# A small decoder on eight cores: third projection ahead of the first values, and the layers' feed-forward norm spread by transposes of stride-zero columns

## The chip, the cores and the metric

One Trainium2 chip, eight cores, all running the same program on their own element of the batch; no core talks to another. The metric is the device time in microseconds (us) of the slowest core.

## What is computed

The reference takes x (8 x 128 tokens x 128 features) and a context of the same shape. Three things are added to x in turn: eight blocks of a feature-wise attention with a small network, one gated cross attention, and six layers of local attention with a gated network. Only the last is touched here:

```python
def ffn_layer(x, g, bln, W1, b1, W2, b2):
    mu = x.mean(-1, keepdims=True)
    var = ((x - mu) ** 2).mean(-1, keepdims=True)
    xn = (x - mu) / jnp.sqrt(var + 1e-05) * g + bln
    hg = xn @ W1 + b1
    a, gate = jnp.split(hg, 2, -1)
    return a * jax.nn.gelu(gate, approximate=False) @ W2 + b2
for i in range(DEPTH):                      # 6 layers, 16 heads of 64, windows of 32
    x = attn_layer(shift_tokens(x), Wqkv[i], q_scale[i], k_scale[i], Wo[i]) + x
    x = ffn_layer(shift_tokens(x), ln_g[i], ln_b[i], W1[i], b1[i], W2[i], b2[i]) + x
```

In `attn_layer` queries and keys are scaled to length one, rotated, and compared within a band of 33 tokens; values and output projection are one product. All of it is float32.

## The kernel before

Each engine runs a program written out by hand, and semaphores order the engines against each other. There is no planner: an engine does its instructions in the order in which they stand, and a wait holds everything behind it on that engine. A core holds its 128 tokens whole; `x` stands turned, features on partitions and tokens along the free axis (`xs`), so that a projection is one matmul with `xs` or a weight as the stationary operand.

A layer takes the 16 heads in four groups, t = 0 to 3. The first group's keys and queries are projected on their own (`first_keys` into bank 1, `first_queries` into bank 4), the others in one matmul of 512 columns each (`queries_keys(l, t)`, into bank (t + 1) mod 2). `values(l, t)` multiplies `xs` with weights `wvo`, in which value and output projection are already one. ScalarE squares queries and keys, VectorE sums the squares (`norms`) and rotates (`first_norms_and_rotation`, `rotate`), GpSimd adds the rotated halves and scales the keys, TensorE turns them (`turn_qk`), and one engine copies them back to SBUF (`qkt`). Then TensorE puts the band's mask into PSUM (`masks`) and adds the products (`scores`), VectorE takes the maxima and makes the offsets, ScalarE the exponentials (`exps`), TensorE turns the weights and multiplies them with the values (`weigh`).

The waits that matter here: `queries_keys(l, 2)` writes bank 1, in which the first keys lie, so it waits for the two rotations of them on VectorE (`ab_ready`, "k0", line 910). `masks(l, 2)` reuses the banks of the first scores and waits for their exponentials. `scores(l, 2)` waits for VectorE's copy of the third queries and keys (line 933).

After the last `weigh` comes the network. ScalarE and VectorE copy the result, shifted by a token in half of the features, to `xms`; TensorE turns it (`x_ps`, bank 1), VectorE takes mean and variance per token (`bn_stats`, `bn_aggr` into `mv`), GpSimd raises the variance to the power -1/2 (`ln_r`, line 1016), VectorE scales (`xn`, line 761), TensorE turns back (`turn_norm`, line 268) and VectorE multiplies with the norm's scale and adds its bias, now one number per partition (`xnf`, line 767). Six matmuls of line 568 project: three halves of the gate for ScalarE's gelu with bias `par3`, three of the other half, which VectorE adds a bias to and multiplies (line 994); three more go down again.

`keep_clock(n, bank)` (line 274) are n matmuls of 512 columns whose result nobody reads; they stand where TensorE waits.

Of the kernel before, what the change touches and what calls it, by code (L numbers as in the profile page):

```python
# [37 lines left out]
FILL_BACK, FILL_CTX, FILL_QF, FILL_LF, FILL_DD, FILL_CT, FILL_GN = 3, 5, 1, 4, 9, 1, 5  # L38
FILL_XMS, FILL_LN3, FILL_XNF, FILL_UU, FILL_XS = 2, 7, 1, 1, 2

# [48 lines left out]
KQ_BANKS = [1, 4]  # L89
X_BANK = 1  # L90
SLOTS = 2

# [19 lines left out]
def ln_layer(n):  # L112
    return LN_LOC + 1 + n
# [20 lines left out]
def program(nc, A):  # L134
    ctx = ExitStack()
    with ctx:
        def sb(name, shape, dt=F32):
            return ctx.enter_context(nc.sbuf_tensor(name, shape, dt))
# [31 lines left out]
        ln_r = sb("ln_r", [128, 1])  # L170
        xn = sb("xn", [128, D])

        w1 = sb("w1", [128, BLOCKS, W1_COLS])
# [81 lines left out]
        def at(kind, item, l):  # L255

            own = [i for i, engine in MAKERS[kind].items() if engine == MAKERS[kind][item]]
            return by(kind, item), (2 if kind == "ab_ready" else 1) * (len(own) * l + own.index(item) + 1)  # L260
# [3 lines left out]
        def _(pe):  # L264
# [184 lines left out]
            def masks(l, t):  # L449

                if t == 0:
                    pe.wait_ge(*at("ab_ready", "q0", l))
                if t == 1:
                    pe.wait_ge(*at("v_sb", 1, l))
                    pe.wait_ge(*at("v_sb", 2, l))
                if t >= 2:
                    pe.wait_ge(*at("exp_sb", t - 2, l))
                for b in S_BANKS[t % 2]:
                    pe.matmul(ps[b][:, 0:256].rearrange("p (j k) -> p j k", j=2), ident_h[:, :],
                              winmask_h[:, :].unsqueeze(1).to_broadcast([128, 2, 128]), start=True, stop=False,  # L460
                              skip_group_check=True)
# [36 lines left out]
            def weigh(l, t, first=0, heads=4, part=None):  # L498
# [5 lines left out]
                m.then_inc(by("av_ps", t if part is None else part), 1)  # L504

            def layer(l):
                w = w3[l % SLOTS]
# [4 lines left out]
                first_queries(l)  # L512
                queries_keys(l, 1)
                values(l, 0)
                queries_keys(l, 2)
                values(l, 1)
# [37 lines left out]
                keep_clock(FILL_LN3, 4)  # L554
                turn_norm(ln_layer(l))

                last = l == LAYERS - 1
                pe.wait_ge(sem("xmid_ready"), l + 1)
                if last:
                    pe.matmul(ps[0][:, 0:D], xmid[:, :], ident, start=True, stop=False)  # L560
                    pe.matmul(ps[0][:, 0:D], ones_row[:, :], rows[:, R_B2:R_B2 + D], start=False, stop=False)
                else:
                    pe.matmul(ps[0][:, 0:S], ident, xmid[:, :], start=True, stop=False)
                keep_clock(FILL_XNF, X_BANK)
                pe.wait_ge(sem("xnf_ready"), l + 1)
# [19 lines left out]
        def _(act):  # L585
# [115 lines left out]
            def layer(l):  # L701
# [5 lines left out]
                inverse_norms(l, 0, K_HEADS, "k0")  # L707
                fetch_v(l, 0)
                logs(l, 0, Q_HEADS, "q0")
                squares(l, 2)  # L710
                inverse_norms(l, 0, Q_HEADS, "q0")
                fetch_v(l, 1)
                fetch_qk(l, 0)
# [19 lines left out]
                act.activation(xms[0:64, :], ps[0][0:64, 0:S], ACT.Copy).then_inc(sem("xms_lo"), 1)  # L733
                act.preload_act_table_set(GELU_SET)
                for c, ((o, m), b) in enumerate(zip(DI_CHUNKS, (2, 3, 4))):
                    act.wait_ge(sem("g3_ps"), 3 * l + c + 1)
                    act.activation(gl3[0:m, c, :], ps[b][0:m, 0:S], ACT.Gelu,
                                   bias=par3[0:m, l, Q_BG + c:Q_BG + c + 1]).then_inc(sem("gl_sb"), 1)
                if l < LAYERS - 1:
# [11 lines left out]
        def _(dve):  # L751
            st = Steps(dve, sem("dve_step"))

            def layer_norm(ln, src):

                own = stats[LN_EPS[ln]]
                st.mark(dve.bn_stats(own[:, 0:6], src))
                st.settle()
                dve.bn_aggr(mv[:, :], own[:, :]).then_inc(sem("ln_v_ready"), 1)  # L759
                dve.wait_ge(sem("ln_rstd"), ln + 1)  # L760
                dve.tensor_scalar(xn[:, :], src, mv[:, 0:1], ln_r[:, 0:1], ALU.subtract, ALU.mult)\  # L761
                    .then_inc(sem("xn_ready"), 1)
# [197 lines left out]
            def layer(l):  # L960
# [27 lines left out]
                dve.wait_ge(sem("x_ps"), l + 1)  # L988
                layer_norm(ln_layer(l), ps[X_BANK][:, 0:D])
                turned_norm(ln_layer(l), xnf[:, :], p[:, Q_G:Q_G + 1], p[:, Q_B:Q_B + 1], sem("xnf_ready"))  # L990
                for c, ((o, m), b) in enumerate(zip(DI_CHUNKS, (6, 7, 5))):
                    dve.wait_ge(sem("a3_ps"), 3 * l + c + 1)
                    dve.wait_ge(sem("gl_sb"), 3 * l + c + 1)
                    dve.scalar_tensor_tensor(out=uu3[0:m, c, :], in0=ps[b][0:m, 0:S], scalar=p[0:m, Q_BA + c:Q_BA + c + 1],
                                             in1=gl3[0:m, c, :], op0=ALU.add, op1=ALU.mult).then_inc(sem("uu_ready"), 1)
# [164 lines left out]
```

## Time and profile before

| | |
|---|---|
| three runs | 312.84, 312.95, 313.05 us; median 312.95 |
| the profiled execution | 313.03 us, span of its slowest core 311.2 us |
| busy, share of the span | TensorE 90%, weight loads 59%, VectorE 58%, ScalarE 56%, GpSimd 25% |
| chain that ended last | TensorE 64%, VectorE 22%, issue 6%, ScalarE 4%, GpSimd 2% |
| eight blocks and cross attention | to about 128 us |
| six layers | from about 129 us, a start every 30.4 us |

The span runs from the first to the last instruction of a core; 1.8 us of the execution lie around it. A busy TensorE says little, as the fill matmuls count too. The chain says which engine's work was waited for at each moment, and the timeline when each group of instructions started. A TensorE group's last instruction ends later than its successor starts, because matmuls are pipelined: the rhythm is read from start to start.

### The profile page before, as it was taken

What the parts mean: (1) busy time and instruction counts of PE and PEld (TensorE: products, weight loads), DVE (VectorE), ACT (ScalarE), POOL (GpSimd) and SP (SyncE); (2) the same over time, 40 slices, a digit from 0 to 9 for tenths busy, and PEclk for the clock granted to TensorE, in tenths of its full rate; (3) what the DMA queues carried; (4) which work ended last, traced back from release to release, by engine and by line L of the source; (5) the groups of instructions that cost most, each with busy time, mean ns of one, the idle gap of its engine ahead of it and who ended that gap; (6) DMA issues with size and microseconds to landing.
All of it is one profiled execution on the core that took longest, in us unless ns stands there. A gap on an engine that the chain in (4) does not pass through costs nothing.

```text
span 311.2 us, 4704 instructions; the slowest of 8 cores (310.2 to 311.2 us)
## 1 busy us (share of the span) xinstructions
PE 281.0 (90%) x1640; PEld 183.7 (59%) x1640; DVE 180.4 (58%) x520; ACT 174.6 (56%) x495; POOL 77.6 (25%) x131
## 2 busy tenths in 40 slices
PE   2998887988879888999999999999999999999896
PEld 1565454655657644447765775587549755965574
DVE  2434535335354335698368827883787388647963
ACT  1243432556657531268467846694668467855782
POOL 1010120101201010373035304520551055105510
PEclk9999999999999999888888888888888888888899
DMA  6999950031333000000032004100500050000000
GB/s 116 298 336 367 323 199 2 1 109 35 127 137 135 3 0 0 0 0 3 1 122 86 0 2 155 50 2 1 197 11 0 0 207 0 1 2 0 0 3 8
DMA packets 4633, 23.65 MB, mean 76 GB/s; under 512 B 897, under 2 KB 1793, under 8 KB 3073
## 3 DMA queue, kind: packets, MB, share of 16 engines
q1 hardware_dynamic: 4610, 23.36, 22.1%
q8 instruction: 13, 0.21, 0.3%
q14 instruction: 10, 0.08, 0.1%
HBM read 23.29 MB, written 0.07 MB: 75 GB/s over the span
## 4 chain that ended last, share of the span: by engine, by line
PE 64%; DVE 22%; issue 6%; ACT 4%; POOL 2%; DMA 1%; SPq 0%; POOLq 0%; DVEq 0%
PE ps L274 11%; PE ps L502 7%; PE ps L425 6%; PE ps L468 4%; PE ps L435 4%; PE ps L568 3%; DVE mx L923 3%; PE ps L333 3%; PE ps L483 3%; PE ps L338 2%; DVE wf L901 2%; DVE off L926 2%; PE ps L268 2%; PE ps L445 2%; PE ps L282 2%
## 5 line engine op out<-in xcount | busy, mean ns | idle before, releaser
L274 PE MATMUL ps<-ident_h 128*128 128x512 bf16 x223 | 64.9, 415 | 0.2 <-ACT wvo L593 0.2
L1016 POOL TENSOR_TENSOR ln_r<-mv,minus_half 128x1 f32<-128x1 f32 x25 | 13.8, 553 | 145.3 <-DVE mv L759 145.3
L274 PEld LDWEIGHTS ps<-ident_h 128*128 128x128 bf16 x223 | 21.8, 106 | 20.9 <-issue 8.0
L1051 POOL TENSOR_TENSOR wf<-wf 128x512 f32<-128x512 f32 (+1 forms) x30 | 31.6, 1053 | 5.2 <-DVE wf L910 2.6
L435 PE MATMUL ps<-wvo,xs 128*128 128x512 f32 x48 | 29.6, 702 | 0.0
L502 PE MATMUL ps<-pt,w 128*128 128x128 f32 x192 | 28.6, 305 | 0.0
L502 PEld LDWEIGHTS ps<-pt,w 128*128 128x128 f32 x192 | 26.5, 218 | 0.4
L901 DVE TENSOR_TENSOR wf<-ps,tabs 128x512 f32<-128x512 f32 x36 | 23.0, 678 | 0.0
L923 DVE TENSOR_REDUCE mx<-ps 128x2 f32<-128x256 f32 x48 | 18.0, 417 | 7.8 <-PE ps L468 7.3
L468 PEld LDWEIGHTS ps<-qkt 64*128 64x128 f32 x192 | 14.5, 214 | 12.5 <-ACT qkt L671 9.5
L425 PE MATMUL ps<-w,xs 128*128 128x512 f32 x36 | 21.6, 687 | 0.0
L794 DVE TENSOR_TENSOR yy<-act,ps 128x128 f32<-128x128 f32 x16 | 4.6, 288 | 28.8 <-ACT act L610 21.1
L468 PE MATMUL ps<-qkt 64*128 64x128 f32 x192 | 19.6, 330 | 1.5 <-DVE qkt L933 0.4
L664 ACT ACTIVATE w<-ps 128x512 f32<-128x512 f32 x24 | 14.4, 600 | 11.3 <-PE ps L435 11.3
L607 ACT ACTIVATE hh<-ps,par 128x128 f32<-128x128 f32 x32 | 9.1, 368 | 18.9 <-PE ps L333 18.9
L445 PE MATMUL ps<-cst,wf 128*128 128x128 f32 x96 | 17.1, 308 | 1.6 <-POOL wf L1057 1.6
L268 PE MATMUL ps<-cst,xn 128*128 128x128 f32 x25 | 8.5, 339 | 10.3 <-DVE xn L761 5.6
L1057 POOL TENSOR_TENSOR wf<-wf,inv 128x256 f32<-128x256 f32 x24 | 14.7, 613 | 12.3 <-ACT inv L660 11.8
L445 PEld LDWEIGHTS ps<-cst,wf 128*128 128x128 f32 x96 | 12.2, 153 | 8.0 <-issue 4.0
L268 PEld LDWEIGHTS ps<-cst,xn 128*128 128x128 f32 x25 | 3.5, 141 | 21.5 <-DVE xn L761 16.9
L1046 POOL TENSOR_SCALAR ss<-ss 128x4 f32<-128x4 f32 (+1 forms) x24 | 5.6, 233 | 40.2 <-DVE ss L908 36.0
L599 ACT ACTIVATE ekq<-ps,minus_one 128x128 f32<-128x128 f32 x16 | 5.1, 364 | 17.6 <-PE ps L316 17.6
(189 smaller groups left out, 584.2 us busy)
## 6 DMA issues: line engine op xcount, KB each, us to landing
w<-in_w_dram SPq DMA_DIRECT2D x6, 1557.0 KB, 7.9
wf<-in_wf_dram SPq DMA_DIRECT2D x6, 1024.0 KB, 5.9
w<-in_w_dram SPq DMA_DIRECT2D x7, 768.0 KB, 15.5
w<-in_w_dram SPq DMA_DIRECT2D x1, 576.0 KB, 6.6
qks<-in_qk_scale_dram SPq DMA_DIRECT2D x1, 384.0 KB, 19.8
cst<-in_consts_dram SPq DMA_DIRECT2D x1, 320.0 KB, 7.1
w<-in_w_dram SPq DMA_DIRECT2D x1, 192.0 KB, 4.4
tok<-in_x_dram SPq DMA_DIRECT2D x1, 64.0 KB, 2.0
```

What stands on the lines that cost most here:

```text
L268: pe.transpose(ps[5][:, 0:S], xn[:, :], ident).then_inc(sem("xnt_ps"), 1)
L274: pe.matmul(ps[bank][:, :].rearrange("p (h t) -> p h t", h=4), ident_h[:, :], ident_h[:, :].unsqueeze(1).to_broadcast([128, 4, 128]), star ...
L425: pe.matmul(ps[(t + 1) % 2][:, :], xs[:, :], w3[l % SLOTS][:, W_QK + 512 * t:W_QK + 512 * t + 512], start=True, stop=True).then_inc(by("qk ...
L435: pe.matmul(ps[V_BANKS[t]][:, :], xs[:, :], wvo[:, l, 4 * t:4 * t + 4, :].rearrange("p h f -> p (h f)"), start=True, stop=True).then_inc(b ...
L445: m = pe.transpose(ps[2 + t % 2][:, 128 * i:128 * i + 128], a3[t][:, 2 * i:2 * i + 2, :].rearrange("p a e -> p (a e)"), ident)
L468: m = pe.matmul(ps[S_BANKS[t % 2][p]][:, S * j:S * j + S], qkt[t % 2][f, j, :], qkt[t % 2][f, 2 + j, :], start=False, stop=True, skip_grou ...
L502: m = pe.matmul(ps[0][:, 0:S], v3[:, 4 * t + h, :], pt3[t % 2][:, h, :], start=False, stop=(t == QUADS - 1 and h == 3))
L664: act.activation(v3[:, 4 * t:4 * t + 4, :], ps[V_BANKS[t]][:, :].rearrange("p (h f) -> p h f", h=4), ACT.Copy)\
L901: dve.tensor_tensor(dst[t][:, :, :].rearrange("p (c h) e -> p c h e", c=2), bank, tabs[:, l, i, :, :].unsqueeze(2).to_broadcast([128, 2, 4 ...
L923: st.mark(dve.tensor_reduce(mx3[t][:, p, :], scores, AX.X, ALU.max))
L1051: pool.tensor_tensor(a, a, b[:, :, ::-1, :], ALU.add).then_inc(by("added", of), 1)
L1057: pool.tensor_tensor(a3[t][:, K_HEADS, :], a3[t][:, K_HEADS, :], inv3[t][:, K_HEADS].unsqueeze(2).to_broadcast([128, 4, DH]), ALU.mult)\
```

## The change

Three edits, all in the six layers.

First, `queries_keys(l, 2)` goes ahead of `values(l, 0)` on TensorE; on ScalarE the copy of the first values (`fetch_v(l, 0)`) goes behind the squares and inverse norms of that projection's time.

Second, the norm's bias no longer goes through the projection with the rest. Since the projection is linear, W1 times the bias is a vector of its own: `w1_columns` makes it by six matmuls of one column each, which TensorE runs ahead of the masks of the third scores, into columns 384 to 389 of bank 5. VectorE adds the projection's bias (`cols3`), and ScalarE and VectorE use `cols3` where they used `par3`.

Third, the norm. The tokens are normalised where they stand turned: the mean and the power -1/2, one number per partition, are each spread over all partitions by a transpose whose stationary operand is that column read 128 times (stride zero). VectorE subtracts the mean from `xms` (`xc3`) and multiplies with the scale and the spread power in one operation. The old scaling, the transpose of its result and the step with the bias are gone; the fill ahead of them is 2 matmuls in place of 7, and the residual's product stands between the two new transposes.

```diff
-FILL_XMS, FILL_LN3, FILL_XNF, FILL_UU, FILL_XS = 2, 7, 1, 1, 2
+FILL_XMS, FILL_LN3, FILL_XNF, FILL_UU, FILL_XS = 2, 2, 1, 1, 2
...
+                if t == 2:
+                    w1_columns(l)
...
+            def w1_columns(l):
+                for c in range(6):
+                    o = W_G3 + (DI if c >= 3 else 0) + 128 * (c % 3)
+                    m = pe.matmul(ps[C_BANK][:, C_COLS + c:C_COLS + c + 1], w3[l % SLOTS][:, o:o + 128], par3[:, l, Q_B:Q_B + 1],
+                                  start=True, stop=True, skip_group_check=True)
+                m.then_inc(sem("cols3_ps"), 1)
...
+                queries_keys(l, 2)
                 values(l, 0)
-                queries_keys(l, 2)
                 values(l, 1)
...
-                turn_norm(ln_layer(l))
+                pe.wait_ge(sem("ln_v_ready"), ln_layer(l) + 1)
+                pe.transpose(ps[X_BANK][:, C_MEAN:C_MEAN + S], mv[:, 0:1].to_broadcast([128, 128]), ident)\
+                    .then_inc(sem("mean_ps"), 1)
...
-                keep_clock(FILL_XNF, X_BANK)
+                pe.wait_ge(sem("ln_rstd"), ln_layer(l) + 1)
+                pe.transpose(ps[6][:, 0:S], ln_r[:, 0:1].to_broadcast([128, 128]), ident).then_inc(sem("r_ps"), 1)
...
+                keep_clock(FILL_XNF, 4)
...
-                fetch_v(l, 0)
                 logs(l, 0, Q_HEADS, "q0")
                 squares(l, 2)
                 inverse_norms(l, 0, Q_HEADS, "q0")
+                fetch_v(l, 0)
...
+                act.wait_ge(sem("cols3_ready"), l + 1)
...
-                                   bias=par3[0:m, l, Q_BG + c:Q_BG + c + 1]).then_inc(sem("gl_sb"), 1)
+                                   bias=cols3[0:m, 3 + c:4 + c]).then_inc(sem("gl_sb"), 1)
...
-                layer_norm(ln_layer(l), ps[X_BANK][:, 0:D])
-                turned_norm(ln_layer(l), xnf[:, :], p[:, Q_G:Q_G + 1], p[:, Q_B:Q_B + 1], sem("xnf_ready"))
+                moments(ln_layer(l), ps[X_BANK][:, 0:D])
+                dve.wait_ge(sem("cols3_ps"), l + 1)
+                dve.tensor_tensor(cols3[:, :], ps[C_BANK][:, C_COLS:C_COLS + 6], p[:, Q_BA:Q_BA + 6], ALU.add).then_inc(sem("cols3_ready"), 1)
+                dve.wait_ge(sem("mean_ps"), l + 1)
+                st.mark(dve.tensor_tensor(xc3[:, :], xms[:, :], ps[X_BANK][:, C_MEAN:C_MEAN + S], ALU.subtract))
+                dve.wait_ge(sem("r_ps"), l + 1)
+                st.settle()
+                dve.scalar_tensor_tensor(out=xnf[:, :], in0=xc3[:, :], scalar=p[:, Q_G:Q_G + 1], in1=ps[6][:, 0:S],
+                                         op0=ALU.mult, op1=ALU.mult).then_inc(sem("xnf_ready"), 1)
...
-                    dve.scalar_tensor_tensor(out=uu3[0:m, c, :], in0=ps[b][0:m, 0:S], scalar=p[0:m, Q_BA + c:Q_BA + c + 1],
+                    dve.scalar_tensor_tensor(out=uu3[0:m, c, :], in0=ps[b][0:m, 0:S], scalar=cols3[0:m, c:c + 1],
                                              in1=gl3[0:m, c, :], op0=ALU.add, op1=ALU.mult).then_inc(sem("uu_ready"), 1)
```

`moments` is the first half of `layer_norm`: `bn_stats` and `bn_aggr`. The order on the engines follows the code. A row is a line, an operation, written from read tiles, the shape, and the semaphores it waits for; the line numbers after the change are the new file's. On TensorE at a layer's start, before (`wvo` marks the values, `w_0` with 512 columns the projections):

```order
L425 MATMUL ps<-w_0,xs 128x512 [waits xa_ready]
L435 MATMUL ps<-wvo,xs 128x512
L425 MATMUL ps<-w_0,xs 128x512 [waits ab_ready_dve]
L435 MATMUL ps<-wvo,xs 128x512
L459 MATMUL ps<-winmask_h,ident_h 128x256 [waits ab_ready_dve]
```

and after:

```order
L429 MATMUL ps<-w_0,xs 128x512 [waits xa_ready]
L429 MATMUL ps<-w_0,xs 128x512 [waits ab_ready_dve]
L439 MATMUL ps<-wvo,xs 128x512 x2
L465 MATMUL ps<-winmask_h,ident_h 128x256 [waits ab_ready_dve]
L465 MATMUL ps<-winmask_h,ident_h 128x256
```

The first values have moved behind the projection that waits for VectorE. On TensorE around the third scores (`qkt`), before:

```order
L445 MATMUL ps<-cst,wf 128x128 x3
L435 MATMUL ps<-wvo,xs 128x512 [waits ab_ready_dve]
L459 MATMUL ps<-winmask_h,ident_h 128x256 [waits exp_sb_act]
L459 MATMUL ps<-winmask_h,ident_h 128x256
L468 MATMUL ps<-qkt 128x128 [waits qkt_sb_dve]
```

and after (`par` is the norm's bias, a column of `par3`):

```order
L439 MATMUL ps<-wvo,xs 128x512 [waits ab_ready_dve]
L517 MATMUL ps<-par,w_0 128x1 [waits exp_sb_act]
L517 MATMUL ps<-par,w_0 128x1 x5
L465 MATMUL ps<-winmask_h,ident_h 128x256 x2
L474 MATMUL ps<-qkt 128x128 [waits qkt_sb_dve]
```

Six products of one column stand between the last values and the masks, and the wait for the exponentials has moved onto the first of them. On VectorE in the norm, before:

```order
L757 BN_STATS stats<-ps 128x6 [waits x_ps]
L759 BN_AGGR mv<-stats 128x2 [waits dve_step]
L761 TENSOR_SCALAR xn<-ps,mv,ln_r 128x128 [waits ln_rstd]
L767 TENSOR_SCALAR xnf<-ps,par 128x128 [waits xnt_ps]
L994 SCALAR_TENSOR_TENSOR w<-ps,par,w 128x128 [waits gl_sb,a3_ps] x2
```

and after:

```order
L778 BN_STATS stats<-ps 128x6 [waits x_ps]
L780 BN_AGGR mv<-stats 128x2 [waits dve_step]
L1015 TENSOR_TENSOR cols<-ps,par 128x6 [waits cols3_ps]
L1017 TENSOR_TENSOR xc<-xms,ps 128x128 [waits mean_ps]
L1020 SCALAR_TENSOR_TENSOR xnf<-xc,par,ps 128x128 [waits dve_step,r_ps]
L1026 SCALAR_TENSOR_TENSOR w<-ps,cols,w 128x128 [waits gl_sb,a3_ps,cols3_ready]
```

The step that waited for GpSimd's power is gone; the last operation waits for the power's transpose instead, and the subtraction for the mean's.

## Rows read from the trace of the kernel before

**Rows 1.** Stretches: us, busy PE, PEld, DVE, ACT, POOL, granted clock, DMA, GB/s.

```profile
124.00:126.00 2.00, 2.00 (x6) 0.58 (x5) 1.30 (x10) 0.00 (x0) 1.01 (x1) 0.50 0.00 0
...
158.00:189.00 31.00, 30.27 (x163) 19.83 (x160) 21.05 (x53) 20.59 (x66) 10.04 (x15) 0.81 0.14 52
...
292.00:298.00 6.00, 5.52 (x43) 3.97 (x44) 5.35 (x16) 5.19 (x24) 2.92 (x3) 1.00 0.01 1
```

**Rows 2.** Chain of waits, one middle layer: start us, us, what.

```profile
196.44 0.78 PE ps L468 x8
...
202.26 0.69 DVE qkt L933
...
203.00 0.83 PE ps L468 x8
...
210.47 2.15 PE ps L502 x16
```

**Rows 3.** Timeline, layer starts: start us, us, engine, line, operation, tiles, count.

```profile
130.68 0.75 DVE L910 TENSOR_TENSOR wf<-ps,tabs 128x256 f32<-128x256 f32 x2
...
130.85 1.02 PE L435 MATMUL ps<-wvo,xs 128*128 128x512 f32 x2
...
189.09 0.79 PE L410 MATMUL ps<-w,xs 128*128 128x256 f32 x2
...
189.70 0.70 PE L414 MATMUL ps<-w,xs 128*128 128x256 f32 x2
...
190.23 1.23 PE L425 MATMUL ps<-w,xs 128*128 128x512 f32 x2
...
190.67 0.75 DVE L910 TENSOR_TENSOR wf<-ps,tabs 128x256 f32<-128x256 f32 x2
...
191.28 1.23 PE L435 MATMUL ps<-wvo,xs 128*128 128x512 f32 x2
...
219.49 0.78 PE L410 MATMUL ps<-w,xs 128*128 128x256 f32 x2
```

**Rows 4.** Timeline, TensorE around the third scores, a middle and the last layer.

```profile
202.43 0.44 PE L459 MATMUL ps<-winmask_h,ident_h 128*128 128x256 bf16 x2
...
293.32 0.38 PE L459 MATMUL ps<-winmask_h,ident_h 128*128 128x256 bf16 x2
...
294.14 0.71 PE L468 MATMUL ps<-qkt 64*128 64x128 f32 x8 [0.43 <-DVE qkt L933]
```

**Rows 5.** Timeline, matmuls of few columns; and L435's weight loads, ns min/median/max.

```profile
112.19 0.39 PE L364 MATMUL ps<-gates,ctx_feat 128*128 128x8 f32 x2
...
112.66 1.24 PE L274 MATMUL ps<-ident_h 128*128 128x512 bf16 x5
...
122.29 1.08 PE L398 MATMUL ps<-ctx_tok,ct 128*128 128x32 f32 x8 [0.47 <-ACT ct L635]
...
123.20 1.00 PE L274 MATMUL ps<-ident_h 128*128 128x512 bf16 x3
...
L435 PEld LDWEIGHTS ps<-wvo,xs x48: 190/223/224, 130.4 to 292.5; 128*128 128x128 f32 x48
```

**Rows 6.** Timeline, norm of a middle layer; and L994's VectorE durations.

```profile
213.79 0.20 DVE L759 BATCH_NORM_AGGREGATE mv<-stats 128x2 f32<-128x9 f32 x1
...
214.06 0.57 POOL L1016 TENSOR_TENSOR ln_r<-mv,minus_half 128x1 f32<-128x1 f32 x1 [7.97 <-DVE mv L759]
...
214.67 0.41 DVE L761 TENSOR_SCALAR xn<-ps,mv,ln_r 128x128 f32<-128x128 f32 x1 [0.68 <-POOL ln_r L1016]
...
215.13 0.35 PE L268 MATMUL ps<-cst,xn 128*128 128x128 f32 x1
...
215.53 0.41 DVE L767 TENSOR_SCALAR xnf<-ps,par 128x128 f32<-128x128 f32 x1 [0.45 <-PE ps L268]
...
215.99 1.63 PEld L568 LDWEIGHTS ps<-xnf,w 128*128 128x128 f32 x12 [0.43 <-DVE xnf L767]
...
L994 DVE SCALAR_TENSOR_TENSOR w<-ps,par,w x18: 338/351/352, 156.6 to 308.0; 128x128 f32<-128x128 f32 x12, 85x128 f32<-85x128 f32 x6
```

More of the change, by code:

```diff
@@ L90 @@
 X_BANK = 1
+C_BANK, C_COLS, C_MEAN = 5, 384, 128
 SLOTS = 2
@@ L171, in program @@
         xn = sb("xn", [128, D])
+        xc3 = sb("xc3", [128, S])
+        cols3 = sb("cols3", [128, 6])
         w1 = sb("w1", [128, BLOCKS, W1_COLS])
@@ L560, in layer @@
                     pe.matmul(ps[0][:, 0:D], xmid[:, :], ident, start=True, stop=False)
-                    pe.matmul(ps[0][:, 0:D], ones_row[:, :], rows[:, R_B2:R_B2 + D], start=False, stop=False)
                 else:
                     pe.matmul(ps[0][:, 0:S], ident, xmid[:, :], start=True, stop=False)
-                keep_clock(FILL_XNF, X_BANK)
+                pe.wait_ge(sem("ln_rstd"), ln_layer(l) + 1)
+                pe.transpose(ps[6][:, 0:S], ln_r[:, 0:1].to_broadcast([128, 128]), ident).then_inc(sem("r_ps"), 1)
+                if last:
+                    pe.matmul(ps[0][:, 0:D], ones_row[:, :], rows[:, R_B2:R_B2 + D], start=False, stop=False)
+                keep_clock(FILL_XNF, 4)
                 pe.wait_ge(sem("xnf_ready"), l + 1)
@@ L752, in _, with moments @@
             st = Steps(dve, sem("dve_step"))
-            def layer_norm(ln, src):
+            def moments(ln, src):
                 own = stats[LN_EPS[ln]]
@@ L759, in layer_norm @@
                 dve.bn_aggr(mv[:, :], own[:, :]).then_inc(sem("ln_v_ready"), 1)
+            def layer_norm(ln, src):
+                moments(ln, src)
                 dve.wait_ge(sem("ln_rstd"), ln + 1)
@@ L988, in layer @@
                 dve.wait_ge(sem("x_ps"), l + 1)
-                layer_norm(ln_layer(l), ps[X_BANK][:, 0:D])
-                turned_norm(ln_layer(l), xnf[:, :], p[:, Q_G:Q_G + 1], p[:, Q_B:Q_B + 1], sem("xnf_ready"))
+                moments(ln_layer(l), ps[X_BANK][:, 0:D])
[7 more added lines that the diff above has]
+                                         op0=ALU.mult, op1=ALU.mult).then_inc(sem("xnf_ready"), 1)
+                dve.wait_ge(sem("cols3_ready"), l + 1)
                 for c, ((o, m), b) in enumerate(zip(DI_CHUNKS, (6, 7, 5))):
```

## The prediction, made before the changed kernel ran

> **What bounds the kernel now.** I read the granted clock by stretch first [rows 1], because nearly everything here is TensorE time. Through a whole layer (158 to 189 us) this core is granted 0.81 of full speed, between its two levels, 1.2 and 2.4 GHz; from about 292 us, inside the last layer, it is 1.00 again. Prices of TensorE work taken at 1.00 must therefore be raised for five layers.
>
> Then the chain of waits through one layer, 187.5 to 219 us [rows 2]. The layers start 30.4 us apart (189.09 and 219.49) [rows 3] and their chains read alike. The reader is to see three parts. From the first projection up to the first scores (ending 197.22) every piece is TensorE with no gap, so anything that holds it there is paid in full. From there to 202.95 the chain lies on VectorE: maxima, offsets, sums and rotation, and the copy of the third queries and keys. From 203.00, the third scores, to the last weighted values (ending 212.62) it is TensorE again without a gap. So TensorE has room only between its own end of the masks before the third scores and 203.00. After 212.62 comes the feed-forward part: a string of single steps over VectorE, GpSimd and TensorE, in which each step's time counts.
>
> **Part one: the third projection ahead of the first values.** The same instructions in another order, so no busy time is added; the wait is the question. The third projection writes bank 1, which holds the first keys, and waits for VectorE's two rotations of them (L910). Before, the first values (0.53 us a pass, no wait) stood in front of it and covered that. In a middle layer the rotations end at 190.67 + 0.75 = 191.42; TensorE is ready for its next projection at 191.28 [rows 3]. From VectorE's end to TensorE's weight load takes 0.05 us elsewhere (215.94 to 215.99) [rows 6]. A first projection that starts after a stall takes 0.61 us to the next one (189.09 to 189.70) where one in a stream takes 0.53 (189.70 to 190.23), so the restart costs another 0.08. The third projection then comes as if started at 191.42 + 0.13 = 191.55 in place of 191.28, 0.27 us late, and with the 0.03 us between a weight load and its matmul 0.28 is my value. Queued behind the wait are the first and second values, the masks, the turning of the first queries and keys, the fourth projection and the first scores; the chain goes straight through them [rows 2], so the 0.28 us reaches VectorE's maxima. In the first layer TensorE still runs at 1.00 and is ready at 130.85, while the rotations end at 131.43 [rows 3]: 131.43 + 0.13 - 130.85 = 0.71. Sum 5 x 0.28 + 0.71 = **+2.1 us**. Lower bound 0, if the release comes just in time; a gain is excluded, since what the earlier projection feeds (its squares on ScalarE, its sums and rotation on VectorE) is finished while VectorE waits for the first scores anyway. ScalarE's copy of the first values goes later, but it is wanted only by the third values, five matmul groups on.
>
> **Part two: six column products before the masks of the third scores.** They compute W1 times the norm's bias, one column each. A float32 matmul goes in two passes, each with its own 128-column weight load, so 12 loads and 12 passes of one column. No row has one column; the nearest are passes of 32 and of 8. The eight passes of 32 columns at L398 take 0.91 us to the next start, 0.08 of it a restart: 0.104 us each at clock 1.00. The four passes of 8 columns from 112.19 to 112.66 take 0.118 each [rows 5]. Going from 32 to 8 columns saved nothing, so the weight load sets the pace. That load grows with the lower clock: 190 ns at the shortest, in the first layer at 1.00, 223 at the median [rows 5]. At 0.81 the two prices are 0.128 and 0.145; I take 0.133, near the row with the longer run of passes: 12 x 0.133 = 1.6 us. Bounds are 12 x 0.104 = 1.25, were the load not slowed at all, and 12 x 0.145 = 1.74.
>
> What hides them: the third values go before, the masks after. Before the change the masks start at 202.43, are through 0.26 us later and the scores start at 203.00 [rows 2, 4]. That room of 0.31 us, and the restart of 0.08 that falls away when TensorE no longer waits, make 0.39. Exposed: 1.6 - 0.39 = 1.2 us a layer (0.86 to 1.35). VectorE, ScalarE and GpSimd get no use out of their earlier ends, because the maxima, exponentials and turnings that follow all hang on these scores. In the last layer the clock is back at 1.00: 12 x 0.107 (between the two prices, near the first) = 1.3, and the room is 294.14 - 293.32 - 0.21 = 0.61 [rows 4], with the restart 0.68: 0.6 us. Sum 5 x 1.2 + 0.6 = **+6.6 us** (4.9 to 7.4).
>
> A rule bears on this. The trace shows the load slower at the lower clock (190 against 223 ns) [rows 5]. The Trainium skill, "TensorE: Matmul & The Clock Gate", section "LDWEIGHTS (loading the stationary operand)", gives a load as columns over 1.2, 107 ns for 128 columns, with no term for the granted clock; by that the 12 would be 1.28 us at either clock. It agrees with the 0.104 at clock 1.00 and not with the growth at 0.81, so the slower load stays in my sum and the constant one is a rival.
>
> **Part three: the norm.** Before, GpSimd's power ends at 214.06 + 0.57 = 214.63. Then follow VectorE's scaling (0.41, L761), the transpose (its start to VectorE's next start 0.40), VectorE's scale and bias (0.41, L767), and the projections load weights at 215.99 [rows 6]: 1.36 us after the power. After, the mean is spread while GpSimd works on the power: bn_aggr ends at 213.99, and a transpose at 214.04 gives VectorE its start at 214.44; the subtraction, at most the 0.41 us of L767, is over by 214.85. The power's result goes to TensorE at 214.67, as it went to VectorE; the transpose takes the same 0.40, VectorE starts at 215.07, later than 214.85, and one scalar_tensor_tensor with a column operand (0.35, like L994) [rows 6] ends at 215.42; the projections load at 215.47. Gain 0.52 us. The column sum of six numbers stands between bn_aggr and the subtraction, in the 0.4 us for which VectorE waits for the transpose anyway. Five fill matmuls fewer cost nothing by themselves, since TensorE waits there; kept, they would hold the mean's transpose back. The residual's product now goes between the two transposes and fits in the 0.6 us of the power. Stride-zero weights are no new price: L386 loads them already, among the ordinary loads. Sum 6 x 0.52 = **-3.1 us**. Bounds: -2.4, if the last VectorE operation takes the 0.41 of the old one and the two transposes in a row 0.06 more, and -3.4, if the transposes' share shrinks by 0.05 a layer.
>
> **Sum.** +2.1 + 6.6 - 3.1 = +5.6 us. The profiled execution had a span of 311.2 us and a time of 313.03, so 1.8 us lie around the span; its time is 0.08 above the median 312.95. Added to the median: **318.6 us**, 1.8% slower.
>
> **The rivals.**
> - Weight loads not slowed by the clock: 5 x (1.25 - 0.39) + 0.6 = 4.9 for part two, +3.9 in all, 316.9 us. For it: the 0.104 of the longest run of passes. Against: 190 and 223 ns. Chance 0.13. By the 107 ns of that page of the Trainium skill it would be 317.0.
> - The moved projection finds its bank free or its delay is taken up later: +3.5, 316.5 us. Against: 191.42 lies behind 191.28 and the chain has no gap. Chance 0.10.
> - The other side: one-column passes go much faster than any pass seen, the next weight load hidden behind the third values and the masks. With all twelve inside the 0.39 us of room, 2.1 - 3.1 = -1.0 us remain: 311.9 us. It decides at 0.049 us a pass, where part two is worth 1.0 us (5 x (0.59 - 0.39)); from 0.039 down the kernel is faster by over 0.6 us. It speaks for this that no row has one column; against it that 8 columns cost as much as 32. Chance 0.12 for passes so short, 0.08 of it for under 0.039.
> - The clock falls to its lower level: on this core it was 0.50 for 124 to 126 us [rows 1], after a stretch of waiting, transposes and 32-column passes; the change puts 12 tiny passes, and transposes for fills, into every layer. 2 us at 0.50 for 0.81 cost 2 x (1 - 0.50/0.81) = 0.8 us, six times: +4.6, 323.2 us. Against: TensorE waits in each layer before the change too, and the mean of a whole one is 0.81 [rows 1]. Chance 0.05.
>
> **How the numbers follow.** The forecast has 0.60; it runs from the rivals just under it to 2.1 + 7.4 - 2.4 = +7.1, 320.1 us. With the two rivals just under it, and 1 us for the place at which the clock returns to 1.00 (5.6 us of work moved from one side to the other is worth 0.19 of that), 315.0 to 321.0 should hold 8 in 10. A measurement of this kernel can tell about 0.2%, 0.6 us, from no change: faster 0.08, same 0.04, slower 0.88.
>
> **What would show it.** In the changed trace: a weight load of the third projection in a middle layer that starts behind L910's end, the next start 0.28 us late; twelve loads from the end of the third values on, 1.6 us to the masks, and third scores that wait for no VectorE copy; GpSimd's power to the projections' load in 0.84 us instead of 1.36; layers 31.4 us apart instead of 30.4. It is wrong if the twelve passes take under 0.6 us, if the third scores still wait for VectorE, or if a granted clock of 0.50 shows inside a layer.

## The result, and the profile after

| | before | after |
|---|---|---|
| median of four runs | 313.0 us (312.84 to 313.31) | 304.53 us (304.43 to 304.99) |
| the profiled execution, its span | 313.03, 311.2 us | 304.61, 302.8 us |
| a middle layer, start to start | 30.40 us | 28.62 us |

The ratio is 0.9731 [0.9714, 0.9748]: 2.7% faster, where 1.8% slower was forecast. In single executions of some kernels below a pair of cores or more is granted another clock than the rest, and the time is that of the slowest core; where that matters, the spread or the list of times is given.

The view of the cores, two of the kernel after (span and mean granted clock; all eight have 301.9 to 302.8 us and 0.994 to 1.000):

```profile
core 3: 302.4 us, clock 0.994
core 7: 302.8 us, clock 1.000
```

Before, the means were 0.898 to 0.904. The view by stretch says where that changed; columns as in [rows 1]. Kernel before:

```profile
132.00:133.00 1.00, 1.00 (x3) 0.38 (x2) 1.00 (x4) 0.89 (x3) 0.93 (x3) 1.00 0.00 0
133.00:134.00 1.00, 1.00 (x5) 0.30 (x4) 1.00 (x3) 0.75 (x3) 1.00 (x3) 0.83 0.00 0
140.00:290.00 150.00, 146.84 (x785) 97.87 (x785) 101.55 (x253) 99.14 (x314) 49.08 (x73) 0.81 0.12 44
292.00:294.00 2.00, 1.70 (x8) 0.85 (x8) 1.89 (x5) 1.39 (x9) 1.73 (x2) 0.99 0.00 0
```

Kernel after:

```profile
133.00:134.00 1.00, 1.00 (x4) 0.48 (x3) 1.00 (x3) 0.83 (x3) 1.00 (x3) 1.00 0.00 0
140.00:290.00 150.00, 138.31 (x888) 93.78 (x889) 108.39 (x275) 106.13 (x343) 53.26 (x79) 1.00 0.12 44
```

The granted clock is the third figure from the right. Before, it falls to 0.81 at 133 us, in the first layer's start, and is back at about 292 us. After, it does not fall on any core while the layers run: more instructions (888 matmuls for 785 in the same 150 us) take less TensorE time.

The timeline of the kernel after, first and second layer's start, then the third scores, the norm and the next two layers' starts (as [rows 3, 4, 6]):

```profile
130.13 1.02 PE L429 MATMUL ps<-w,xs 128*128 128x512 f32 x2
...
130.81 0.75 DVE L934 TENSOR_TENSOR wf<-ps,tabs 128x256 f32<-128x256 f32 x2
...
131.62 1.13 PE L429 MATMUL ps<-w,xs 128*128 128x512 f32 x2 [0.46 <-DVE wf L934]
...
159.43 0.75 DVE L934 TENSOR_TENSOR wf<-ps,tabs 128x256 f32<-128x256 f32 x2
...
160.23 1.13 PE L429 MATMUL ps<-w,xs 128*128 128x512 f32 x2 [0.30 <-DVE wf L934]
...
170.29 1.40 PE L517 MATMUL ps<-par,w 128*128 128x1 f32 x12
...
171.55 0.38 PE L465 MATMUL ps<-winmask_h,ident_h 128*128 128x256 bf16 x2
...
171.86 0.72 PE L474 MATMUL ps<-qkt 64*128 64x128 f32 x8
...
181.96 0.57 POOL L1048 TENSOR_TENSOR ln_r<-mv,minus_half 128x1 f32<-128x1 f32 x1 [7.11 <-DVE mv L780]
...
182.58 0.32 PE L581 MATMUL ps<-cst,ln_r 128*128 128x128 f32 x1
...
183.34 1.37 PEld L588 LDWEIGHTS ps<-xnf,w 128*128 128x128 f32 x12 [0.61 <-DVE xnf L1020]
...
186.58 0.67 PE L414 MATMUL ps<-w,xs 128*128 128x256 f32 x2
...
215.20 0.67 PE L414 MATMUL ps<-w,xs 128*128 128x256 f32 x2
```

The edits do what the prediction said, each in its place. The third projection waits for VectorE (0.46 us of idle TensorE in the first layer, 0.30 in the second). Twelve passes of one column take 171.55 - 170.29 = 1.26 us, and the third scores behind them wait for no copy. From the power's end (182.53) to the projections' load it is 0.81 us. The chain of waits now lists the columns where [rows 2] had VectorE's copy:

```profile
170.46 1.23 PE ps L517 x12
171.69 0.24 PE ps L465 x2
171.93 0.65 PE ps L474 x8
```

### The profile page after: what moved, and what is told of

The parts are those of the page before. It is cut to its first block, busy times and chain, and to the rows that moved or that the text cites. A ratio compares the mean times of both kernels' runs of the same rounds, so it can differ in the third digit from the quotient of the medians.

```text
span 302.8 us, 4818 instructions; the slowest of 8 cores (301.9 to 302.8 us)
## 1 busy us (share of the span) xinstructions
PE 262.9 (87%) x1688; PEld 173.8 (57%) x1688; DVE 179.7 (59%) x526; ACT 174.6 (58%) x495; POOL 77.5 (26%) x131
## 4 chain that ended last, share of the span: by engine, by line
PE 55%; DVE 16%; ACT 10%; POOL 8%; issue 8%; DMA 2%; SPq 0%; POOLq 0%; ACTq 0%; DVEq 0%
PE ps L508 6%; PE ps L278 6%; PE ps L439 5%; PE ps L429 4%; PE ps L449 3%; PE ps L337 3%; PE ps L489 3%; PE ps L342 2%; PE ps L474 2%; PE ps L517 2%; POOL wf L1083 2%; POOL ln_r L1048 2%; POOL wf L1089 2%; ACT L761 2%; PE ps L286 2%
## 5 line engine op out<-in xcount | busy, mean ns | idle before, releaser
L278 PE MATMUL ps<-ident_h 128*128 128x512 bf16 x193 | 53.8, 392 | 0.7 <-DVE gv L896 0.5
L278 PEld LDWEIGHTS ps<-ident_h 128*128 128x128 bf16 x193 | 18.1, 104 | 15.8 <-issue 2.8
L508 PE MATMUL ps<-pt,w 128*128 128x128 f32 x192 | 25.0, 278 | 0.0
L439 PE MATMUL ps<-wvo,xs 128*128 128x512 f32 x48 | 24.2, 606 | 0.0
L508 PEld LDWEIGHTS ps<-pt,w 128*128 128x128 f32 x192 | 22.8, 192 | 0.7
L429 PE MATMUL ps<-w,xs 128*128 128x512 f32 x36 | 19.0, 610 | 2.0 <-DVE wf L934 2.0
L449 PE MATMUL ps<-cst,wf 128*128 128x128 f32 x96 | 15.2, 281 | 4.2 <-POOL wf L1089 4.2
L474 PE MATMUL ps<-qkt 64*128 64x128 f32 x192 | 17.2, 297 | 0.9
L272 PE MATMUL ps<-cst,xn 128*128 128x128 f32 x19 | 6.4, 336 | 11.1 <-DVE xn L785 6.4
L950 DVE SCALAR_TENSOR_TENSOR off<-mx,inv 128x4 f32<-128x4 f32 x24 | 12.6, 525 | 2.6
```

The costliest lines, as they stand in the source:

```text
L278: pe.matmul(ps[bank][:, :].rearrange("p (h t) -> p h t", h=4), ident_h[:, :], ident_h[:, :].unsqueeze(1).to_broadcast([128, 4, 128]), star ...
L429: pe.matmul(ps[(t + 1) % 2][:, :], xs[:, :], w3[l % SLOTS][:, W_QK + 512 * t:W_QK + 512 * t + 512], start=True, stop=True).then_inc(by("qk ...
L439: pe.matmul(ps[V_BANKS[t]][:, :], xs[:, :], wvo[:, l, 4 * t:4 * t + 4, :].rearrange("p h f -> p (h f)"), start=True, stop=True).then_inc(b ...
L449: m = pe.transpose(ps[2 + t % 2][:, 128 * i:128 * i + 128], a3[t][:, 2 * i:2 * i + 2, :].rearrange("p a e -> p (a e)"), ident)
L474: m = pe.matmul(ps[S_BANKS[t % 2][p]][:, S * j:S * j + S], qkt[t % 2][f, j, :], qkt[t % 2][f, 2 + j, :], start=False, stop=True, skip_grou ...
L508: m = pe.matmul(ps[0][:, 0:S], v3[:, 4 * t + h, :], pt3[t % 2][:, h, :], start=False, stop=(t == QUADS - 1 and h == 3))
```

## The experiments

Two theories stood at first. A: the clock is spared by the first layer's start, where the wait now breaks TensorE's run of projections; the edits cost about what was forecast. B: the lighter work inside the layers (one-column passes, fewer fills, transposes) spares it. Each run stands beside runs of the kernel before on the same chip; those gave 312.8 to 312.9 us as median everywhere but for the last two experiments.

### One part at a time

`e1_reorder_only`: the kernel before with the first edit alone.

```diff
+                queries_keys(l, 2)
                 values(l, 0)
-                queries_keys(l, 2)
```

> The kernel before with the third projection ahead of the first values (and ScalarE's copy moved with it), nothing else. Theory A, the granted clock stays at 1.00 because TensorE waits about half a microsecond at the first layer's start, just where the clock fell to 0.81 before (133 us): clock 1.00 in all layers, about 304 us. Theory B, the clock is kept up by the lighter norm (five fill matmuls fewer a layer) and the column products, which come later in a layer: clock 0.81 from the first layer on, and 313.0 + 2.1 = 315 us, the cost that I forecast for this part.

Measured 303.01 us against 312.8, all cores at 0.994 to 1.000. The reorder alone brings the clock back, so B is not needed. Timeline of e1, two layer starts, 28.35 us apart:

```profile
185.93 0.67 PE L410 MATMUL ps<-w,xs 128*128 128x256 f32 x2
...
214.28 0.67 PE L410 MATMUL ps<-w,xs 128*128 128x256 f32 x2
```

`e2_norm_columns_only`: the kernel after with the old order.

```diff
-                queries_keys(l, 2)
                 values(l, 0)
+                queries_keys(l, 2)
```

> The changed kernel with the first values and the third projection in the old order. Theory A: the clock falls at 133 us as before, to 0.81, and the time is 313.0 + 6.6 - 3.1 = 316.5 us. Theory B: clock 1.00 throughout, 303 to 305 us.

Measured 317.38, 317.53, 318.13 and 328.12 us, median 317.83. In the profiled execution (318.13) the clock falls on all eight cores where it fell before; in the two shortest, four cores kept 0.994 to 1.000. Here the columns are seen at 0.81, 205.52 - 204.01 = 1.51 us (timeline of e2, TensorE):

```profile
190.67 0.78 PE L414 MATMUL ps<-w,xs 128*128 128x256 f32 x2
...
204.01 1.65 PE L517 MATMUL ps<-par,w 128*128 128x1 f32 x12
...
205.52 0.42 PE L465 MATMUL ps<-winmask_h,ident_h 128*128 128x256 bf16 x2
...
221.84 0.79 PE L414 MATMUL ps<-w,xs 128*128 128x256 f32 x2
```

B falls: lighter layers do not keep the clock, and at 0.81 norm and columns together cost 31.17 - 30.40 = 0.77 us a layer. One of e2's layers (222 to 254 us) was a us longer still: in it the clock fell to the lower level, 0.50, from about 238.5 to 242 us, behind columns that started at 235.17. Each of the eight cores did so once, 3.0 to 3.5 us after the start of the columns of one of its layers. That is most of the distance to 316.5, and it is the prediction's last rival, seen once a core and not in every layer.

`e3_columns_only`: the kernel before with the column products, their result unused.

```diff
+                if t == 2:
+                    w1_columns(l)
```

> The kernel before with the six column products a layer added at the same place, their result unused. Theory A: clock 0.81 as before, and the products cost 1.2 us a layer, 319.6 us. Theory B, if the tiny products are what spares the clock: 1.00 and 305 to 308 us.

Measured 321.69 us (320.06 to 322.09), 2 us more than expected. The layer's own step came as forecast: timeline of e3, three layer starts; the later two lie 31.67 us apart, 1.27 more than in [rows 3].

```profile
158.79 0.78 PE L412 MATMUL ps<-w,xs 128*128 128x256 f32 x2
...
191.49 0.78 PE L412 MATMUL ps<-w,xs 128*128 128x256 f32 x2
...
223.16 0.79 PE L412 MATMUL ps<-w,xs 128*128 128x256 f32 x2
```

The layer from 158.79 took 32.70 us, one more; its clock was below 0.81 (view by stretch of e3), 0.50 from about 175 to 178.5 us, again behind its columns:

```profile
160.00:190.00 30.00, 29.41 (x161) 20.33 (x160) 19.68 (x49) 18.66 (x62) 10.04 (x15) 0.78 0.12 47
```

This profile is of the shortest execution (320.06 us, 0.5 over the expectation); what made the others up to 2 us longer is not traced to a place. In eight of the nine executions some cores kept 1.00, and their spans were 302 to 304 us beside 317 to 320: the price of the clock within one execution.

`e4_two_fills`: the kernel before with 2 fill matmuls in place of 7.

```diff
-FILL_XMS, FILL_LN3, FILL_XNF, FILL_UU, FILL_XS = 2, 7, 1, 1, 2
+FILL_XMS, FILL_LN3, FILL_XNF, FILL_UU, FILL_XS = 2, 2, 1, 1, 2
```

> The kernel before with 2 in place of 7 fill matmuls ahead of the norm's transpose, nothing else. Theory A: the clock falls at 133 us as before, and the time stays within 0.3 us of 313.0. Theory B, if the fills' share of the load decides: clock 1.00 from somewhere in the layers on, and 304 to 308 us.

Measured 312.80, 313.68, 313.78 and 320.55 us, median 313.73; in the profile (313.68) the clock still falls at 133 us, so fewer fills spare nothing. The 0.9 us more is a miss: there only core 2 is longer than the rest (311.9 us against 310.1 to 310.5), and its clock falls to 0.50 from about 305.5 to 308.5 us, in the last layer's norm, behind a wait of 1.28 us where the five fills that are left out stood.

### Which layer, and is it the wait

`e5_reorder_first_layer` and `e6_reorder_later_layers`: the reorder in layer 0 alone, and in the others alone (on ScalarE likewise).

```diff
-                values(l, 0)
-                queries_keys(l, 2)
+                if l == 0:          # e6: if l > 0
+                    queries_keys(l, 2)
+                    values(l, 0)
+                else:
+                    values(l, 0)
+                    queries_keys(l, 2)
```

> The kernel before with the third projection ahead of the first values in the first layer alone; layers two to six as before. Theory A, the run of dense projections at the first layer's start is what trips the clock, and a wait there is enough: clock 1.00 to the end, and with no wait in five layers (0.46 us each) 300.5 to 301 us against 303.0 with the wait in all. Theory A2, each layer's dense start can trip it: the clock falls to 0.81 around the second layer's start (158 us) and the time is 308 to 312 us.

> The opposite: the old order in the first layer, the new one in layers two to six. Theory A: the clock falls at 133 us and stays at 0.81 for 160 us whatever follows; 313.0 + 5 x 0.28 = 314.4 us. Were the load over all layers what counts, the clock would come back earlier: below 308 us.

Measured 300.82 us, ratio 0.9613 [0.959, 0.9636], and 314.41 us, ratio 1.0047 [1.0029, 1.0065]. One layer of six makes the whole gain; in the other five the reorder is the small loss forecast. Timeline of e6, 30.66 us from layer to layer:

```profile
189.20 0.79 PE L410 MATMUL ps<-w,xs 128*128 128x256 f32 x2
...
219.86 0.79 PE L410 MATMUL ps<-w,xs 128*128 128x256 f32 x2
```

`e7_wait_first_layer`: the kernel before, nothing reordered, but the first values of layer 0 wait for the rotations too.

```diff
+                if l == 0:
+                    pe.wait_ge(*at("ab_ready", "k0", l))
                 values(l, 0)
```

> The kernel before in its old order, with one wait added: in the first layer the first values wait for VectorE's rotations of the first keys. This is the wait without the order. Theory A: clock 1.00 to the end and the time of the run with the first layer reordered, 300.5 to 301 us. If the order itself is what spares the clock, it falls at 133 us: 313.5 us.

Measured 300.52 us, ratio 0.9605 [0.9581, 0.9628]. Timeline of e7, TensorE: the wait, and two layer starts.

```profile
129.99 1.02 PE L425 MATMUL ps<-w,xs 128*128 128x512 f32 x2
...
131.47 1.13 PE L435 MATMUL ps<-wvo,xs 128*128 128x512 f32 x2 [0.46 <-DVE wf L912]
...
185.50 0.67 PE L410 MATMUL ps<-w,xs 128*128 128x256 f32 x2
...
213.43 0.67 PE L410 MATMUL ps<-w,xs 128*128 128x256 f32 x2
```

A wait of under half a us, added to one layer, takes 12 us away. The later layers are those of the kernel before at 1.00: 27.93 us for 30.40, so the clock is worth 2.47 us a layer, 12.4 in five.

`e8_no_columns`: the kernel after without the column products and with `par3` as the bias.

```diff
-                if t == 2:
-                    w1_columns(l)
...
-                                   bias=cols3[0:m, 3 + c:4 + c]).then_inc(sem("gl_sb"), 1)
+                                   bias=par3[0:m, l, Q_BG + c:Q_BG + c + 1]).then_inc(sem("gl_sb"), 1)
```

> The changed kernel without the six column products; the projections' biases are then those of the network alone, so the product of W1 with the norm's bias is left out. Clock 1.00. By the trace at that clock the norm's chain is 0.52 us shorter a layer than the old one (0.80 for 1.32 from the power to the projections), so 303.0 - 3.1 = 299.9 us, and the changed kernel's 304.5 minus that, 4.6 us, is the price of the products, 0.77 us a layer. If the products are hidden at the higher clock, 304 us.

Measured 299.59 us, ratio 0.9572 [0.9544, 0.96]. Timeline of e8, 27.84 us between layers, where the kernel after has 28.62 and e1 has 28.35: at 1.00 the columns cost 0.78 us a layer and the norm gains 0.51.

```profile
184.74 0.67 PE L414 MATMUL ps<-w,xs 128*128 128x256 f32 x2
...
212.58 0.67 PE L414 MATMUL ps<-w,xs 128*128 128x256 f32 x2
```

`e10_wait_norm_columns`: e2 with the wait of e7, that is, the change with its first edit replaced by one wait.

```diff
+                if l == 0:
+                    pe.wait_ge(*at("ab_ready", "k0", l))
                 values(l, 0)
                 queries_keys(l, 2)
```

> The old order with the wait in the first layer alone, and the new norm with its column products where the change has them. At clock 1.00 the parts should add: 300.5 (e7) - 3.1 (norm) + 4.7 (products) = 302.1 us, and layers 28.2 us apart. With a second gap in a layer that lets the clock fall to 0.50, 303 us or more.

Measured 302.54 us, ratio 0.9672 [0.9655, 0.9689]: 2 us under the change, since the later layers no longer pay for the reorder.

### What of the wait spares the clock

`e9_wait_filled`: e7, with three fill matmuls in the wait.

```diff
+                if l == 0:
+                    keep_clock(3, 3)
+                    pe.wait_ge(*at("ab_ready", "k0", l))
```

> The kernel before with the wait of the run e7 in the first layer, and three fill matmuls (0.64 us at clock 1.00) put into that wait, on a free bank. They end about when the wait does, so nothing else starts later than in e7. Theory A, what spares the clock is that TensorE stands still for half a microsecond there: with the fills it falls at 133 us again, 313 us. Rival, that it is the later start of the rest against the other engines: clock 1.00, 300.5 us.

`e12_projection_in_wait`: e7, with a second copy of the first values' product in the wait, into a bank that nobody reads.

```diff
+                if l == 0:
+                    pe.matmul(ps[3][:, :], xs[:, :], wvo[:, l, 0:4, :].rearrange("p h f -> p (h f)"), start=True, stop=True)
+                    pe.wait_ge(*at("ab_ready", "k0", l))
```

> The kernel before in its old order; in the first layer a second copy of the first values' projection goes to a free bank, so that TensorE streams real float32 data where e7 stood still and e9 had fills; everything behind it starts 0.86 us later than before. If it is the unbroken run of real projections that costs the clock: it falls at 133 us, 313 to 314 us. If it is where the rest then lies against the other engines: clock 1.00, 300.7 us.

Measured 300.9 us, ratio 0.9621 [0.9604, 0.9637], with fills, and 313.62 us, ratio 1.0028 [1.0017, 1.0038], with the product. The timeline of TensorE in the wait and the stretch that follows, in e9:

```profile
130.80 0.81 PE L274 MATMUL ps<-ident_h 128*128 128x512 bf16 x3
131.45 1.10 PE L435 MATMUL ps<-wvo,xs 128*128 128x512 f32 x2
...
131.50:134.20 2.70, 2.70 (x8) 1.17 (x8) 2.70 (x7) 1.73 (x6) 2.64 (x5) 1.00 0.00 0
```

and in e12:

```profile
130.34 1.02 PE L515 MATMUL ps<-wvo,xs 128*128 128x512 f32 x2
131.20 1.02 PE L435 MATMUL ps<-wvo,xs 128*128 128x512 f32 x2
...
131.50:134.20 2.70, 2.70 (x8) 1.09 (x7) 2.60 (x6) 1.38 (x4) 2.63 (x5) 0.90 0.00 0
133.00:140.00 7.00, 6.68 (x35) 3.52 (x33) 5.72 (x12) 4.71 (x15) 4.17 (x7) 0.81 0.01 2
```

TensorE is busy all through in both. So my first form of A, that it must stand still, falls: fills of the identity in the gap spare the clock, a float32 product of real data in it does not. Fills and product differ in data and in type, and no run separates the two. In e12's profiled execution, view of the cores, one pair kept its clock; the other six had 0.898 to 0.904 and 310.9 to 311.5 us:

```profile
core 2: 298.1 us, clock 1.000
core 3: 299.6 us, clock 1.000
```

`e13_fills_for_values`: the first values of layer 0 replaced by four fills, with no wait.

```diff
-                values(l, 0)
+                if l == 0:
+                    keep_clock(3, V_BANKS[0])
+                    ...                    # a fourth one, with the values' semaphore
+                else:
+                    values(l, 0)
```

> The kernel before with the first values of the first layer replaced by four fill matmuls of the same length (0.86 us) into the same bank; every later instruction keeps its place in time, and the first four heads' values of that layer are left out of what is computed. If the run of real projections costs the clock: 1.00 to the end, 300 to 300.5 us, without any wait. If the place against the other engines does: it falls at 133 us, 313 us.

Measured 300.29, 303.75, 306.56 and 313.30 us. Only the first is as expected. In the profile (303.75) no core falls at 133 us, but a pair does later; in the last a pair had means of 0.890 and 0.899, as low as in the kernel before, so that it may have fallen at 133 us. Core 0 of e13, view by stretch:

```profile
140.00:240.00 100.00, 92.39 (x588) 61.39 (x586) 71.64 (x183) 72.11 (x228) 32.64 (x49) 1.00 0.16 49
240.00:260.00 20.00, 19.28 (x106) 12.65 (x107) 17.48 (x41) 15.36 (x55) 9.47 (x14) 0.86 0.26 81
```

The later fall has the same place in its layer: on core 0 that layer's first keys start at 239.97 and the clock falls at about 244.7, behind the second values, where the kernel before has 129.06 and 133.1. So the load at the layers' start decides the fall in this profile, but a kernel that passes the first one can fall at a later one; why at that one, and on one pair only, is open.

### The columns elsewhere

`e11_columns_in_waits`: e10 with the columns in pairs, in place of the norm's fills.

```diff
-                keep_clock(FILL_XMS, 4)
+                w1_columns(l, 0, 2)
...
-                keep_clock(FILL_LN3, 4)
+                w1_columns(l, 2, 2)
...
-                keep_clock(FILL_XNF, 4)
+                w1_columns(l, 4, 2)
```

> As e10, but the six products stand in pairs where TensorE waits in the norm, in place of the fills there: two before the transpose of the layer's input, two before the mean's transpose, two after the power's; the sum with the bias comes behind the norm on VectorE. A pair takes 0.41 us at clock 1.00, as long as the two fills it replaces. If the waits hide them: 300.5 - 3.1 = 297.4 us, up to 298.0. If the fills' absence lets the clock fall to its lower level in the layers: above 300 us, with granted clocks under 0.99.

Measured 299.38, 300.14, 308.67, 312.47, 315.56 and 319.74 us: too spread for a price of the columns. Even the two best miss the expectation. In the profiled one of them (300.14) it is the second branch that came: five of the eight cores fall to 0.50 in the first layer's norm, 0.8 to 1.5 us after the last pair of columns starts, and core 3, the slowest, once more in the last layer's. In the others one or two pairs of cores run at means of 0.84 to 0.93; where they fell is not on record.

`e14_columns_before_second_masks`: e10 with the columns before `masks(l, 1)`, in bank 7, where TensorE waits for VectorE and ScalarE.

```diff
-                if t == 2:
-                    w1_columns(l)
...
                 turn_qk(l, 1)
+                pe.wait_ge(*at("v_sb", 1, l))
+                w1_columns(l)
                 masks(l, 1)
```

> The old order with the wait in the first layer, the new norm, and the six products moved ahead of the masks of the second scores, into bank 7, where TensorE waits for ScalarE and VectorE is late anyway (its maxima start 0.9 us after those scores). Hidden: 300.5 - 3.1 = 297.4 us, up to 297.9. Not hidden, as in the change: 302 us.

One execution took 297.74 us, all cores near 1.00, as expected of hidden columns; the five others took 306.23 to 310.64, with one pair of cores or two at means of 0.92 to 0.95. In the profiled one (309.25) the pair falls at a later layer's start, as in e13: core 0 starts that layer's first keys at 184.00 and is at 0.81 from 189.0. The place is right, the clock is not sure.

`e15_change_columns_earlier` and `e16_change_again`: the kernel after with the columns moved as in e14, and the kernel after itself beside it.

> The changed kernel, new order in all six layers, with the six products ahead of the masks of the second scores (bank 7) instead of the third. The products' price of 4.9 us (304.5 against 299.6 without them) should go: 299.6 to 300.0 us. Whether the clock stays at 1.00 in every run, with a wait at each layer's start but no gap before the third scores, is what e14 leaves open: if the layers' starts decide, it stays; if the gap that the products made decided, some runs show pairs of cores at 0.81 and 305 to 311 us.

> The changed kernel itself once more, for how steady its clock is: 304.5 us in every run with all clocks at 0.99 or 1.00, if the wait at each layer's start is enough; single runs of 310 us and more, with pairs of cores lower, if it is marginal like e14.

On this chip the kernel before took 300.47 us (299.99 to 301.1), its cores at 0.994 to 1.000: the clock did not fall there. The change took 304.18 us, ratio 1.0124 [1.0109, 1.014]: at an equal clock it is slower by 3.7 us. e15 took 300.06 us as median; ten of twelve runs lie between 299.57 and 300.32, and 306.69 and 310.64 are runs with four cores at 0.93 to 0.96. Where it kept the clock its ratio is 0.9985 [0.9976, 0.9994], 0.15% under the kernel before; with the two others its mean is the longer one, 301.4 against 300.4 us. These two, with a wait at every layer's start, are what its expectation named for the case that the gap before the third scores counts too; where they fell is not on record. The change's four runs were steady, but on a chip on which the kernel before is steady as well. Timeline of e15:

```profile
165.43 1.40 PE L516 MATMUL ps<-par,w 128*128 128x1 f32 x12
...
166.69 0.38 PE L463 MATMUL ps<-winmask_h,ident_h 128*128 128x256 bf16 x2
...
169.94 0.71 PE L472 MATMUL ps<-qkt 64*128 64x128 f32 x8 [0.46 <-DVE qkt L957]
```

The passes still take 1.26 us, but the third scores wait 0.46 us for VectorE's copy again: the columns are off the path.

## Why the prediction was wrong

**The step that failed** is the first one: "Prices of TensorE work taken at 1.00 must therefore be raised for five layers." It takes the 0.81 of [rows 1] as a property of the layers, and every rival but one keeps it; that one lets the clock only fall further. Its own trace could have raised the doubt: the clock fell at 133 us, inside the first layer, just behind the place where the prediction itself put the longest new wait, which it counted only as 0.71 us of cost. e5, e7 and e6 show that the first layer's start decides the other five, worth 12.4 us. 12.4 less the 3.7 that the edits cost at an equal clock (e16, on another chip) is 8.7; measured were 8.5.

**The terms of the sum** were close. With the 0.81 kept, the measured sizes add up to 0.63 + 5 x 0.26 + 5 x 1.27 + 0.6 - 6 x 0.50 = +5.9 us (the 0.6 of the last layer is the forecast's), where +5.6 was forecast:

| step, a layer | forecast | at 0.81 | at 1.00 |
|---|---|---|---|
| reorder | +0.28 | +0.26 (e6) | +0.42 (e1 less e7) |
| third projection's delay, first layer | +0.71 | | +0.63 |
| columns' passes | 1.6; 1.3 at 1.00 | 1.51 (e2) | 1.26 |
| columns, exposed | +1.2; 0.6 at 1.00 | +1.27 (e3) | +0.78 (after less e8) |
| norm | -0.52 | -0.50 (e2 less e3) | -0.51 (e8 less e1) |

The first layer's 0.63 is 131.62 - 130.13 less the 0.86 between two such products without a wait (130.34 to 131.20 in e12). It is a delay at one place, and not all of it reaches the layer's end: the first layer lasts 28.51 us in e5 (128.78 to 157.29) and 28.08 on core 0 of e6 (128.47 to 156.55), which has the old order there and kept 1.00, so 0.43 us is paid. With that the sum is +5.7. At 1.00 the reorder costs more, because TensorE is ready sooner and VectorE's rotations take as long as before: the third projection starts at 160.23, 0.05 behind their end at 160.18, as worked out.

**The rivals.** Weight loads not slowed by the clock: refuted; a pass takes 1.51 / 12 = 0.126 us at 0.81 and 0.105 at 1.00. (This step, like the prediction's 0.104, is not a load's own time: that is 192 ns at 1.00, the median of L517 in the kernel after, and 223 ns in e2, and the loads overlap.) The moved projection finding its bank free: refuted by e6. Passes much shorter than any row: refuted, though its sign came true. A clock that falls to its lower level in every layer: refuted for the kernel after, which has 1.00; in e2, at 0.81, each core fell to 0.50 once, behind its columns, at a price of about a us, so such a fall occurs, and six of them were too many. The right rival, a clock that rises, was not among them.

**What stays open**: why single pairs of cores, and the cores of one chip, did not fall with the kernel before; why in e13 and e14 a pair fell at one later layer's start and not at the others, while e5, e7, e9 and e10, which too ease the first layer's start alone, were steady in all sixteen runs; and where cores fell in the runs without a profile, two of e15 among them.

## What to carry to other kernels

Read the granted clock of every core and stretch before anything is priced, find the place where it falls, and give each forecast two sums, one for each clock, if the change touches that place. Compare edits at equal clocks: this change is a loss of 1.2% there and a gain of 2.7% where it brings the clock back, and one wait in one layer (e7) brought more than all of it. Put new TensorE work where TensorE already waits (e15), but keep the fills there (e11, e4), and look at the spread of the runs, since a kernel that keeps the clock in one execution can lose it in the next (e13, e14, e15).

## What the runs showed of the hardware

The 0.81 came and went by the time and not by the work: in the kernel before and in e2, whose layers differ in length, it came at 132 to 134 us on every core and went between 292 and 294. View by stretch of e2:

```profile
133.00:134.00 1.00, 0.92 (x5) 0.29 (x4) 1.00 (x2) 0.83 (x3) 1.00 (x3) 0.89 0.00 0
285.00:290.00 5.00, 4.99 (x12) 2.57 (x12) 3.96 (x11) 2.72 (x9) 2.56 (x6) 0.81 0.00 0
290.00:295.00 5.00, 4.82 (x24) 2.52 (x22) 3.84 (x8) 3.05 (x10) 2.91 (x4) 0.87 0.00 0
295.00:300.00 5.00, 4.16 (x32) 3.06 (x34) 4.71 (x10) 4.19 (x20) 2.96 (x5) 1.00 0.00 2
```

It fell for pairs of cores (cores 2 and 3 of e12 kept 1.00 beside six that did not), and not on every chip (before: 312.8 and 300.47 us). The Trainium skill, "TensorE: Matmul & The Clock Gate", section "Seeing it yourself", tells of a peak-current limit that sets a die's clock to 13/16 while the load lasts, and that depends on the data in the operands. The level (0.81) agrees with the traces, and e9's fills against e12's product fit a dependence on the data, without showing it, as their type differs too; pairs in place of a die, and an end that no change of work marks, are what these runs show instead.
